# Queries and keys of an attention block made in turned layout, with DMAs of rows and masked products in place of transposes

**Profile.** One profiled execution on the slowest core, in us unless ns is written; L12 is line 12 of the kernel. 1 busy time (PEld: TensorE's weight loads), 2 busy tenths in 40 slices (PEclk: granted clock), 3 DMA queues, 4 the chain that ended last, 5 costly groups with the idle time before them and its releaser, 6 DMA issues.

```text
span 170.2 us, 2919 instructions; the slowest of 8 cores (168.5 to 170.2 us)
## 1 busy us (share of the span) xinstructions
PE 148.4 (87%) x932; PEld 103.6 (61%) x932; DVE 126.3 (74%) x471; ACT 112.7 (66%) x220; POOL 71.2 (42%) x109
## 2 busy tenths in 40 slices
PE   3869978799889999998899987999999999999910
PEld 3739855585535676574574454465488767787900
DVE  4568699989688799795867979549659539468881
ACT  3931465568997989877667566676455497874800
POOL 8348707759711413222125781617662480302020
PEclk9999999969999999999999999999999999999995
DMA  4699202150330422411020000000000000000102
GB/s 122 123 281 336 85 0 62 31 202 6 97 134 2 146 89 62 169 35 31 0 53 12 4 0 0 0 4 0 0 0 0 0 4 0 0 2 0 62 4 65
DMA packets 4384, 9.46 MB, mean 56 GB/s; under 512 B 912, under 2 KB 2320, under 8 KB 4368
## 3 DMA queue, kind: packets, MB, share of 16 engines
q1 hardware_dynamic: 3792, 8.66, 16.5%
q10 hardware_dynamic: 576, 0.59, 1.3%
HBM read 4.01 MB, written 0.52 MB: 27 GB/s over the span
## 4 chain that ended last, share of the span: by engine, by line
PE 49%; DVE 18%; ACT 17%; issue 8%; POOL 4%; ACTq 1%; POOLq 1%; DVEq 0%
PE banks L616 9%; PE banks L581 8%; PE banks L597 7%; DVE banks L1115 7%; PE banks L648 7%; PE banks L649 6%; PE banks L501 4%; PE banks L495 3%; ACT probs L820 3%; PE banks L523 2%; ACT alone_all L946 2%; DVE work L1172 2%; DVE work L1169 1%; ACT v_sb L944 1%; DVE qrows_all L1177 1%
## 5 line engine op out<-in xcount | busy, mean ns | idle before, releaser
L1115 DVE CUSTOM_DVE_ANT_0 banks<-banks,later 128x128 f32<-128x128 f32 (+3 forms) x128 | 59.4, 518 | 9.4 <-PE banks L581 9.1
L820 ACT ACTIVATE probs<-banks 128x512 f32<-128x512 f32 (+1 forms) x88 | 45.8, 564 | 7.1 <-PE banks L597 6.8
L581 PE MATMUL banks<-alone_all,qT_all 128*128 128x512 f32 (+1 forms) x88 | 39.2, 450 | 3.5 <-DVE rowmax L1115 3.1
L449 POOL TENSOR_SCALAR_AFFINE_SELECT probs<-probs 128x512 f32<-128x512 f32 x32 | 20.3, 636 | 43.6 <-ACT probs L820 43.5
L597 PE MATMUL banks<-qT_exp,alone_all 128*128 128x128 f32 (+3 forms) x128 | 35.2, 335 | 1.2 <-issue 0.7
L581 PEld LDWEIGHTS banks<-alone_all,qT_all 128*128 128x128 f32 x88 | 16.9, 193 | 20.8 <-DVE rowmax L1115 14.1
L597 PEld LDWEIGHTS banks<-qT_exp,alone_all 128*128 128x128 f32 x128 | 23.1, 197 | 5.4 <-ACT probs L820 3.1
L616 PE MATMUL banks<-probs,v_sb 128*32 128x128 f32 (+3 forms) x256 | 22.2, 441 | 0.9 <-POOL probs L449 0.5
L383 POOL TENSOR_TENSOR rstd<-veps,neg_half 128x4 f32<-128x4 f32 x8 | 8.5, 1060 | 27.2 <-DVE veps L1037 27.2
L1115 DVE DVE_READ_ACCUMULATOR2_ANT rowmax<- 128x1 f32 x128 | 18.1, 141 | 0.0
L649 PE MATMUL banks<-alone_all,w_hi 128*128 128x512 f32 (+1 forms) x48 | 16.4, 356 | 0.0
(11 more groups left out here) (126 smaller groups left out, 255.6 us busy)
## 6 DMA issues: line engine op xcount, KB each, us to landing
ffn_f<-ffn_w SPq DMA_DIRECT2D x4, 704.0 KB, 10.0
w_hi<-ffn_f SPq DMA_DIRECT2D x4, 704.0 KB, 3.5
alone_all<-kT_flat SPq DMA_DIRECT2D x28, 64.0 KB, 2.0
out<-x_sb SPq DMA_DIRECT2D x4, 128.0 KB, 1.9
x_sb<-x SPq DMA_DIRECT2D x1, 256.0 KB, 4.6
wqkv<-qkv_w ACTq DMA_DIRECT2D x1, 192.0 KB, 3.2
qkvb<-qkv_b ACTq DMA_DIRECT2D x1, 192.0 KB, 4.4
x_sb<-x ACTq DMA_DIRECT2D x1, 128.0 KB, 2.8
```

What stands on the lines that cost most here:

```text
L449: nc.gpsimd.affine_select(out=diag, in_=diag, compare_op=ALU.is_ge, fill=0.0, base=0, pattern=[[0, PER], [1, P]], channel_multiplier=-1).t ...
L581: nc.tensor.matmul(banks[:, BANK_S + n % SRING, 0:len(heads) * nk], qT_max[:, u % 2, qt * P:nk], kT[:, u % KRING, heads[0]:heads[-1] + 1, ...
L820: nc.scalar.activation(probs[:, kt, heads[0]:heads[-1] + 1, 0:nq], banks[:, BANK_E + n % ERING, 0:len(heads) * nq].rearrange("p (h n) -> p ...
L1115: last = nc.vector.tensor_tensor_reduce(score, score, later[:, (TILES - 1 - qt) * P:], 1.0, MASKED, ALU.add, ALU.max, rowmax[:, b, qt, hea ...
```

**Timings so far.**

- median of 3 runs: 172.08 us (172.06 to 172.3)
- the profiled execution, own time: 171.92 us
- its span, slowest core: 170.2 us
- spans of all cores: 168.5 to 170.2 us
- granted TensorE clock: 0.98 to 0.99
- busy: PE / DVE / ACT / POOL: 148.4 / 126.3 / 112.7 / 71.2 us
- from 31 to 37 us, granted clock: 0.72
- chain that ended last: PE 49%, DVE 18%, ACT 17%, issue 8%

**Computes.**

```python
def _apply_rope(t, cos, sin):
    return t * cos + _rotate_half(t) * sin          # _rotate_half: (x1, x2) -> (-x2, x1) in each pair
...
qkv = x @ qkv_w.T + qkv_b                           # x is (16, 512, 128), already normed
q, k, v = ...                                       # each (16, 16 heads, 512, 8)
q = _apply_rope(q, cos, sin)
k = _apply_rope(k, cos, sin)
scores = einsum('bhid,bhjd->bhij', q, k) * scale    # causal: -inf above the diagonal
out = (softmax(scores) @ v) ... @ proj_w.T + proj_b
...
x = x + _layernorm(attention(_layernorm(x)))
x = x + _layernorm(ffn(_layernorm(x)))              # silu(w1 x)*(w2 x), two gelu layers 512x512, w3
```

**Patch.** Queries and keys of a half of the channels (two units) now come as one set: a product with the weights as the standing operand gives channels on the partitions and tokens along the row. The rotation needs the neighbour in each pair: for the first set a second product with swapped weight columns gives it, for sets 1 to 3 two DMAs swap the partitions. VectorE rotates set 0 in two halves of the tokens; GpSimd rotates sets 1 to 3 on 512 columns. High and low parts are full-width copies. The rows of unit 0 are gathered by small products with a selection matrix, those of the other units by DMAs of 32 rows each (three for the keys, three for the queries). Keys are set alone by products with a mask column: units 0 and 1 on ScalarE and VectorE, units 2 to 7 on GpSimd. Only the maxima still go through transposes, of 8 rows. The rotary tables grow from 64 KB to 512 KB a core, loaded in two DMAs ahead of the feed-forward weights on the same queue; the value bias is added by TensorE. Warm-up transposes go from 86 to 28. Exponentials come 14 steps behind.

```diff
-EXP_LAG = 15
-M_LAG = 13
-PV_LAGS = (23, 3), (23, 2), (25, 1), (29, 0)
+EXP_LAG = 14
+M_LAG = 12
+PV_LAGS = (22, 3), (22, 2), (24, 1), (28, 0)
...
-KRING = 3
+KRING = QRING = 4
+FLAT_RING = 2
...
-WARM = {"xn0": 28, "q0": 48}
-WARM_LAST = 10
+WARM_FIRST = 28
...
+            sp.dma_start(x_sb[:, 1], x_in[1]).then_inc(x_in_sem[1], 16)
 
             sp.wait_ge(x_in_sem[0], 16 * 2)
-            sp.dma_start(x_sb[:, 1], x_in[1]).then_inc(x_in_sem[1], 16)
+            for n, tokens in enumerate(token_halves):
+                sp.dma_start(ropes[:, :, tokens], rope[:, :, tokens]).then_inc(ropes_in[n], 16)
...
+            def k_rows(u):
+                n, _, at = unit_rows(u)
+                wait_for_set(n)
...
+                for part, source in enumerate((hi, lo, hi)):
+                    sp.dma_start(k_flat[ROWS * part:ROWS * (part + 1), u % FLAT_RING, :].bitcast(F32),
+                                 source[at:at + ROWS, n, :].bitcast(F32)).then_inc(k_in[u % FLAT_RING], 16)
...
+                for odd in range(2):
+                    sp.dma_start(swapped[odd::2], main[1 - odd::2]).then_inc(swapped_in[n - 1], 16)
...
+                if part == 0:
+                    pool.wait_ge(swapped_in[n - 1], 16 * 2)
+                    nc.gpsimd.tensor_tensor(main, main, ropes[:, 0, :], ALU.mult).then_inc(rope_pool, 1)
+                elif part == 1:
+                    nc.gpsimd.tensor_tensor(swapped, swapped, ropes[:, 1, :], ALU.mult).then_inc(rope_pool, 1)
+                elif part == 2:
+                    pool.wait_ge(rope_pool, 3 * n - 1)
+                    nc.gpsimd.tensor_tensor(main, main, swapped, ALU.add).then_inc(rope_pool, 1)
+                else:
+
+                    pool.wait_ge(hi_later, n)
+                    nc.gpsimd.tensor_tensor(lo[:, n, :], main, hi[:, n, :].bitcast(F32), ALU.subtract).then_inc(lo_later, 1)
+
+            def keys_alone(u, head):
...
+                nc.gpsimd.tensor_scalar(kT[0:QK_ROWS, u % KRING, head, :], k_flat[0:QK_ROWS, u % FLAT_RING, :].bitcast(F32),
+                                        head_mask[0:QK_ROWS, head:head + 1], None, ALU.mult).then_inc(alone_made, 1)
...
+                elif kind == "set":
+
+                    pe.wait_ge(f_empty[f_bank("xn1")], f_uses("xn1"))
+                    block = 2 * (int(arg) % 2)
+                    nc.tensor.matmul(bank, wqkv[:, block * P:(block + 1) * P], xnT[:], start=True,
+                                     stop=True).then_inc(f_full[b], 1)
...
+            leave("xn1")
+            act.wait_ge(values0_full, 1)
+            act.wait_ge(consts_made, 2)
+            values(0, banks[:, BANK_E]).then_inc(values_left, 1)
...
+            act.wait_ge(k_in[1], 16 * 3)
+            for head in range(PER):
+                last = nc.scalar.activation(kT[0:QK_ROWS, 1, head, :], k_flat[0:QK_ROWS, 1, :].bitcast(F32), ACT.Copy,
+                                            scale=head_mask[0:QK_ROWS, head:head + 1])
+            last.then_inc(alone1_act, 1)
+            leave("set2")
+            high_later(1)
+            leave("set3")
+            leave("v1")
...
+            def rotate_first(half, part):
+
+                tokens = token_halves[half]
+                cos, sin = (turning[:, n, tokens] for n in range(2))
+                if part < 2:
+                    dve.wait_ge(ropes_in[half], 16)
+                    dve.wait_ge(first_full, 2 * half + part + 1)
+                    nc.vector.scalar_tensor_tensor(out=(cos, sin)[part], in0=banks[:, FIRST_BANKS[half][part], 0:TOKENS // 2],
+                                                   scalar=qkb[:, part:part + 1], in1=ropes[:, part, tokens], op0=ALU.add,
+                                                   op1=ALU.mult).then_inc(rope_dve, 1)
+                else:
+                    dve.wait_ge(rope_dve, 3 * half + 2)
+                    nc.vector.tensor_tensor(cos, cos, sin, ALU.add).then_inc(rope_dve, 1)
```

More of the change, by code:

```diff
@@ L297, in build @@
         out_stored = sem("out_stored")
[L299 to L305, removed]
+        token_halves = [slice(half * TOKENS // 2, (half + 1) * TOKENS // 2) for half in range(2)]
         ones_col = v_sb[:, :, :, :, 0:PER * ROWS].rearrange("p b t g (j r) -> p b (t g) j r", r=ROWS)[:, :, :, :, HD]
-        SPLITS = ((0, PER), (PER, HEADS))
         def at_lag(s, lag):
@@ L339, in _, with wait_for_set @@
             sp.dma_start(scales[:], ffn_s).then_inc(ffn_in, 16)
[L341 to L351, removed]
+            def wait_for_set(n):
+                if n:
+                    sp.wait_ge(hi_later, n)
+                    sp.wait_ge(lo_later, n)
+                else:
+                    sp.wait_ge(hi_first, 2)
+                    sp.wait_ge(lo_first, 2)
@@ new lines, in q_rows, with swap_pairs @@
+            def q_rows(u):
+                n, at, _ = unit_rows(u)
+                if u >= QRING:
+                    sp.wait_ge(e_full, STEPS * (u - QRING + 1))
+                for part, source in enumerate((hi, hi, lo)):
+                    sp.dma_start(qT[ROWS * part:ROWS * (part + 1), u % QRING, :].bitcast(F32),
+                                 source[at:at + ROWS, n, :].bitcast(F32)).then_inc(q_in[u % QRING], 16)
+            def swap_pairs(n):
+                main, swapped = raw[:, n - 1, 0, :], raw[:, n - 1, 1, :]
+                for odd in range(2):
+                    sp.dma_start(swapped[odd::2], main[1 - odd::2]).then_inc(swapped_in[n - 1], 16)
@@ new lines, in _ @@
+            k_rows(1)
+            sp.wait_ge(set_left, 1)
+            swap_pairs(1)
+            q_rows(1)
+            sp.wait_ge(max_ones, 1)
+            for r in range(1, KRING):
+                sp.dma_start(kT[QK_ROWS:SCORE_ROWS, r].bitcast(F32),
+                             kT[QK_ROWS:SCORE_ROWS, 0].bitcast(F32)).then_inc(max_ones_in, 16)
+            for n in (2, 3):
+                sp.wait_ge(f_empty[f_bank(f"set{n}")], f_uses(f"set{n}"))
+                swap_pairs(n)
+            for u in range(2, UNITS):
+                k_rows(u)
+                q_rows(u)
@@ L425, in gelu_low @@
                                         ALU.subtract).then_inc(gelu_lo, 1)
-            nc.gpsimd.memset(v_sb[:, 0], 0.0).then_inc(consts_made, 1)
-            inverse_root("in0")
+            nc.gpsimd.memset(all_ones[:], 1.0)
+            nc.gpsimd.memset(ones_r[:].bitcast(F32), 1.0)
+            nc.gpsimd.memset(pick[:].bitcast(F32), 0.0).then_inc(pick_made, 1)
+            pool.wait_ge(pick_made, 1)
+            for n, (first, groups) in enumerate(((0, (0, 1)), (0, (2,)), (P // 2, (0, 2)), (P // 2, (1,)))):
+                for group in groups:
+                    last = nc.gpsimd.tensor_copy(pick[:, n, ROWS * group:ROWS * (group + 1)],
+                                                 ident_r[:, first:first + ROWS].bitcast(F32))
@@ new lines, in _ @@
+            last.then_inc(pick_made, 1)
+            nc.gpsimd.memset(max_mask[:], 0.0).then_inc(max_mask_made, 1)
+            for row in range(2):
+                pool.wait_ge(max_mask_made, row + 1)
+                nc.gpsimd.affine_select(out=max_mask[:], in_=max_mask[:], compare_op=ALU.not_equal, fill=-1.0,
+                                        base=-QK_ROWS - row, pattern=[[-2, PER]],
+                                        channel_multiplier=1).then_inc(max_mask_made, 1)
+            inverse_root("in0")
@@ new lines, in _ @@
+            pool.wait_ge(v_w_in, 16 * 2)
+            nc.gpsimd.tensor_copy(vb_parts[:, 0, :], vb[:]).then_inc(vb_split, 1)
+            nc.gpsimd.memset(v_sb[:, 0], 0.0).then_inc(consts_made, 1)
+            inverse_root("in1")
+            pool.wait_ge(xn0_turned, 2)
+            pool.wait_ge(ln_rstd, NORMS.index("in1") + 1)
+            for t in range(TILES):
+                last = nc.gpsimd.tensor_scalar(xn[:, t, :], x_sb[:, 1, t, :], meanvar[:, t, 0:1], rstd[:, t:t + 1],
+                                               ALU.subtract, ALU.mult)
@@ L430, in _ @@
+            last.then_inc(xn1_ready, 1)
             pool.wait_ge(consts_made, 2)
             nc.gpsimd.memset(ones_col[:, 0], 1.0).then_inc(consts_made, 1)
[L433 to L437, removed]
             pool.wait_ge(v_cleared, 1)
             nc.gpsimd.memset(ones_col[:, 1], 1.0).then_inc(consts_made, 1)
+            pool.wait_ge(vb_split, 1)
@@ L441, in _ @@
+            nc.gpsimd.tensor_tensor(vb_parts[:, 1, :], vb[:], vb_parts[:, 0, :].bitcast(F32), ALU.subtract).then_inc(vb_split, 1)
+            for wanted in ropes_in:
+                pool.wait_ge(wanted, 16)
+            for part in range(4):
+                rotate(1, part)
+            pool.wait_ge(head_mask_made, 1)
             for s in range(END):
@@ L450, in _ @@
                                                 pattern=[[0, PER], [1, P]], channel_multiplier=-1).then_inc(causal_done, 1)
-                for t in range(TILES):
-                    if s == ROPE_STEPS[t]:
-                        rope_tile(1, t)
+                for n, steps in ROPE_STEPS.items():
```

(138 more changed lines are left out.)

403 lines of the change are left out of this document (177 added, 226 removed).

**Effect.** Slower: a run takes 20.9% more time than it did.

| | before | after |
|---|---|---|
| median | 172.07 us (171.76 to 172.3, 4 runs) | 207.94 us (207.12 to 208.78, 4 runs) |
| profiled execution, own time | 171.92 us | 208.78 us |
| span, slowest core | 170.2 us | 207.1 us |
| mean granted clock of a core | 0.98 to 0.99 | 0.81 to 0.88 |
| busy PE / DVE / ACT / POOL | 148.4 / 126.3 / 112.7 / 71.2 us | 164.7 / 127.3 / 105.6 / 107.5 us |

The ratio is 1.2086, with a 95% interval of 1.2027 to 1.2145: the change made the kernel 21% slower. The forecast was 162.5 us and faster.

The account below looks back on a forecast made before the run. VectorE's maxima were taken to pace the steps, TensorE close to full. From 172.1: less 7.6 (start), 2.5 (unit 2), 1.5 (transposes, copies), 0.3 (shorter lag), plus 1.5 (late rows), 0.8 (clock): 162.5 us, between 159.5 and 166.5.

Parts of the forecast that it names:

- the scenario for a slower kernel: Row DMAs behind weight pieces and GpSimd's masked products hold up units 1 to 7 by 1.8 us each: 177 us; slower 0.05.
- The clock: Less warming of TensorE costs perhaps 0.8 us of clock.
- The start: Before the first score: the new chain takes 6.2 us from 7.8 us, first score at about 14.0 us, 7.6 us sooner.
- Units 0 and 1: First two units of the steps: 18.3 us before the change (39.98 less 21.65), with no gain of their own named.
- a stop near step 12: Unit 1's rows queue behind feed-forward weights, ScalarE waits in order, later sets come late: TensorE stops for about 1.5 us.
- Unit 2 did not come back: Unit 2, 13.0 us before: tile-by-tile splits of the second sequence's rotated rows become a few full-width passes, 2.5 us back.
- the 1.5 us forecast for removed transposes and copies: In the other units, transposes and copies taken from TensorE and ScalarE give perhaps 1.5 us more.

**Why the prediction was wrong.**

The kernel went from 172.07 to 207.94 us, and 162.5 was forecast. (A unit is four heads of a sequence; a core has 8 of them, and scores are made unit by unit.) The main cause is work that had no term in the forecast's sum: 24 masked products of 96x512 on GpSimd, which set the keys of each head alone for units 2 to 7. Before, DMAs did that. Each took 1.56 us, 37.2 us in all, on an engine that also rotates the later queries and keys and masks the probabilities, and the first score of a unit waits for its four products. With each product cut to 128 columns (0.60 us; the keys behind them left out) the kernel took 183.4 us; with all of them done by ScalarE and VectorE it took 179.6 to 181.1 us; and the same 24 products put into the kernel before, with the wait for them, took that from 171.9 to 196.1 us. So at least two thirds of the loss, 24 to 28 us of 35.9 by these three runs, is this one operation.

- **The step that failed first: GpSimd's load was not added up.** The forecast priced the engine's products only in the scenario for a slower kernel, at 1.8 us a unit and 177 us in all. The steps took 39.5 us more (121.9 us from the first maximum to the last split, for 82.4), 4.9 us a unit. Unit 2 shows it: GpSimd was busy 16.3 of its 20.0 us. The Trainium skill, "GPSIMD Engine Reference", section "Engine selection", says that an elementwise operation with one input runs there at roughly line rate. This case's trace does not agree for a product with a column of scalars: 1.56 us for 512 columns and 0.60 for 128 are 2.5 ns a column, where VectorE took 478 ns for the same 512 columns. The measurement decides.
- **The clock.** The forecast gave it 0.8 us, for less warming at the start. In fact, on the slowest core, the waits of 3 to 6 us were followed by stretches at half clock (1.2 GHz in place of 2.4): behind a wait of 5.90 us a product of 512 columns took 0.63 us, ahead of it 0.39, and in unit 3 TensorE was busy 14.97 us where it had been 9.70. The Trainium skill, "TensorE: Matmul & The Clock Gate", section "The HAM clock gate", has the clock halved after idleness and given back after sustained work; the trace agrees as to the first, but here the half clock also stood through 10 us of full work (50 to 60 us, 10.0 of 10 busy). The runs show the clock as the smaller part of the loss. Unit 2 took 19.8 to 20.0 us on all eight cores, at mean clocks of 0.59 to 0.76. With TensorE kept busy by transposes that nobody reads, ahead of each unit from 2 on, the mean clock of the cores, 0.81 to 0.88 without them, was 0.92 to 0.95, and the kernel took 200.9 us: 7.0 us came back, after what the transposes cost. Units 1 and 2 stayed long at a full clock (15.0 and 18.3 us), since TensorE waited there for the last of GpSimd's four products.
- **The start: the direction was right, the size too large for the slowest core.** The first score was forecast for 14.0 us, from 21.65, and came at 17.48 on the slowest core and at 13.7 to 15.6 on the other seven. On six cores GpSimd's zero fill of the values ran beside VectorE's four passes over the first normed rows, which took 2.8 to 3.0 us and not 1.12; on the two cores where the fill began behind the passes they took 1.12 us, and the first score came at 13.7 and 14.6. With the fill held back by an edit, the passes took 1.12 us again. Besides, TensorE of the slowest core stood still for 2.2 us behind its 28 warm-up transposes, and at a granted clock of 0.63 the first products of queries and keys took 2.94 us, for 1.89 us in a run in which that wait was 1.3 us.
- **Units 0 and 1: the gain of the start was given back there.** 18.3 us were expected to stay, with 1.5 us for a stop near step 12, since the rows of unit 1 would be late; they took 31.7 us from the first maximum of unit 0 to that of unit 2, for 17.8 before. TensorE did stop at the first score of unit 1, for 2.4 us, but not for late rows: ScalarE set these keys alone (2.56 us) right behind a fill of 1.90 us, without waiting for rows. That the size was near the forecast is luck. In the kernel with the products moved, unit 0 was at a mean clock of 0.67. Such transposes in its gaps held the clock at full and took unit 0 from 15.5 to 12.8 us, still longer than the 9.1 before. The kernel stayed at 180.5 us: the wait ahead of unit 1 grew from 1.4 to 2.4 us, and unit 1 took 12.4 us at a clock of 0.69, for 11.0 at 0.96.
- **Unit 2 did not come back.** 2.5 us were to be won with the tile-by-tile splits gone. Even with the masked products off GpSimd, unit 2 took 15.1 us on the slowest core and unit 3 15.6, for 13.0 and 9.7 before. Unit 3 took 11.3 us on six other cores at a full clock, and 15.6 on this one at 0.63. GpSimd's passes for the rotation and the low parts took 1.27 us each, twelve of them, and ScalarE, in its order, waited 1.97 us in unit 2 for a rotated set before it could go on with exponentials, and TensorE 2.33 us for those.
- **What held.** The rows by DMA took 2.0 us, and TensorE has no wait for a DMA among its longest. Units 4 to 7 with the products off GpSimd took 39.6 us, for 41.0 before. That fits the 1.5 us forecast for removed transposes and copies, though no run takes these alone away.

Left open: the 8 to 9 us that remain with the products moved lie in units 0 to 3. The trace shows three things there, half clock, ScalarE's place in the chain of unit 1, and GpSimd's rotation. Half clock is worth 2.8 us in unit 0 (by the added transposes) and 4.3 us in unit 3 of the slowest core (by the cores beside it), the first of them partly lost again in unit 1; how the rest divides wasn't tried.

**What to carry to other kernels.**

Add up each engine's work for one period of the loop before trusting a move of work to an engine that looks idle: four products of 1.56 us with four masks of 0.63 are 8.8 us of a unit that had taken 9.3 to 9.7, with rotation on top it is full, and the order of its queue then decides when the critical engine may go on. A whole-kernel busy share (42% here) hides that. And price a wait of TensorE of some microseconds together with the slower products behind it.

**What was not expected of the hardware.**

- A product with a column of scalars of 96x512 in float32: 478 ns on VectorE, 712 on ScalarE, 1559 on GpSimd. A GpSimd product of two tensors of 128x512 took 1.27 us, less than the one with one tensor, and a masking select 0.63.
- VectorE's passes from SBUF were stretched beside GpSimd work: four of 128x128 took 2.91 us beside a zero fill and 1.12 without it, and a masked product of 0.48 us took 1.59 beside a GpSimd product of two tensors.
- The half clock outlasted the wait that came before it by 10 us and more of full work, on some cores: in the kernel with the products moved, the slowest core was at 0.50 from 52 to 68 us with TensorE busy for 15.4 of 16 us, and finished unit 3 at a mean of 0.63, while six cores ran the same unit at 1.00.
